# The linear attention of a fused four-stage kernel placed in pairs of blocks with gaps between them

### What does this kernel compute?

```python
x = x + 0.5 * L0_ffn(ln(x))     # 8 experts, one per token, gelu
x = x + L0_attn(ln(x))          # 16 heads, causal softmax
x = x + 0.5 * L0_ffn(ln(x))
x = x + 0.5 * L1_ffn(ln(x))     # 40 experts, 6 per token, 32 of them real, silu
x = x + L1_attn(ln(x))          # linear attention with decay
x = x + 0.5 * L1_ffn(ln(x))
```

```python
q = x @ Wq + bq
k = elu(x @ Wk + bk) + 1.0
v = x @ Wv + bv
def step(mem, qkv):
    q_t, k_t, v_t = qkv
    read = einsum('bd,bde->be', q_t, mem)
    mem = decay * mem + k_t[:, :, None] * v_t[:, None, :]
    return mem, read
out = scan(step, zeros, (q, k, v)) @ Wo + bo

scores = softmax(x @ classifier.T)
topk_idx = top_k(scores + bias, 6)            # weights: scores * 2.5 at these, else 0
for Wgu, Wd, w_e in experts:                  # 32 experts, every token
    gate, up = split(x @ Wgu.T)
    out += w_e[:, None] * (silu(gate) * up @ Wd.T)
```

### Which lines change?

The linear attention of chunk 0 to 7 goes to the blocks 2, 3, 5, 6, 8, 9, 11, 12 instead of 2 to 9. Every engine asks `la_of(m)` which chunk's linear attention, if any, stands in block m, and `la_of(m - 1)` which chunk's residual is still to be added, so all side work follows the list, the order of the layer norms (`count_ln`) too.

```diff
         ACC, MISC = 6, 7
         BLOCKS = 2 * CHUNKS
-        LA_LAG = 2
+        LA_BLOCKS = [2, 3, 5, 6, 8, 9, 11, 12]
         NEXT_LN = {}
...
         def la_of(m):
 
-            return m - LA_LAG if 0 <= m - LA_LAG < CHUNKS else None
+            return LA_BLOCKS.index(m) if m in LA_BLOCKS else None
```

### What did one profiled run look like?

One profiled execution on the slowest core, in us unless ns is written; L12 is line 12 of the kernel. 1 busy time (PEld: TensorE's weight loads), 2 busy tenths in 40 slices (PEclk: granted clock), 3 DMA queues, 4 the chain that ended last, 5 costly groups with the idle time before them and its releaser, 6 DMA issues.

```text
span 1504.3 us, 27335 instructions
## 1 busy us (share of the span) xinstructions
PE 1145.0 (76%) x8964; PEld 669.9 (45%) x8965; DVE 1003.9 (67%) x2407; ACT 668.8 (44%) x1095; POOL 712.0 (47%) x778
## 2 busy tenths in 40 slices
PE   3009983899999986119973998889888988899998
PEld 2007661466666653017651444444444444344443
DVE  6605435788888874505436787778777776888876
ACT  2303330355555553203321655554555555556655
POOL 5652344133333334543345655555555554556665
PEclk9999995899999995559995999999999999999999
DMA  9244002000000000230004543343324433355553
GB/s 215 92 137 83 27 27 60 1 2 0 0 0 0 0 2 0 81 102 21 23 29 109 128 118 79 79 114 92 86 62 104 100 90 83 92 127 123 133 126 97
DMA packets 84918, 106.90 MB, mean 71 GB/s; under 512 B 9806, under 2 KB 48464, under 8 KB 84188
## 3 DMA queue, kind: packets, MB, share of 16 engines
q1 hardware_dynamic: 80220, 96.27, 26.2%
q0 software_dynamic: 4608, 9.48, 1.9%
HBM read 87.82 MB, written 17.90 MB: 70 GB/s over the span
## 4 chain that ended last, share of the span: by engine, by line
PE 40%; issue 24%; POOL 17%; DVE 11%; ACT 4%; DMA 3%; POOLq 1%; SPq 0%; DVEq 0%; ACTq 0%
POOL R L1728 5%; POOL sorted_x L528 5%; POOL R L1082 3%; DVE PS L1172 2%; PE PS L633 2%; PE PS L820 2%; PE PS L840 2%; PE PS L821 2%; PE PS L822 2%; PE PS L841 2%; PE PS L842 2%; PE PS L830 2%; PE PS L832 2%; PE PS L831 2%; PE PS L621 2%
## 5 line engine op out<-in xcount | busy, mean ns | idle before, releaser
L1172 DVE SCALAR_TENSOR_TENSOR PS<-PS,R 128x512 f32<-128x512 f32 x256 | 177.5, 693 | 141.3 <-POOL R L1082 138.3
L1082 POOL TENSOR_TENSOR R<-R,stage_b 128x512 f32<-128x512 f32 x128 | 162.1, 1270 | 174.4 <-ACT R L994 89.9
L994 ACT ACTIVATE R<-PS 128x512 f32<-128x512 f32 x256 | 153.0, 598 | 145.8 <-PE PS L822 138.4
L1082 POOL TENSOR_TENSOR R<-R,V 128x512 f32<-128x512 f32 x128 | 162.6, 1270 | 115.3 <-ACT R L994 78.6
L1001 ACT ACTIVATE R<-PS 128x512 f16<-128x512 f32 x256 | 152.2, 594 | 114.5 <-DVE PS L1172 113.5
L1165 DVE TENSOR_TENSOR R<-PS,R 128x512 f16<-128x512 f32 x256 | 174.0, 680 | 2.2 <-ACT R L1001 1.3
L550 POOL DMA_INDIRECT tokens_y<-R,target x80 | 81.1, 1014 | 141.2 <-ACT R L703 122.2
L1546 ACT ACTIVATE R<-PS 128x768 f32<-128x768 f32 x128 | 103.5, 808 | 53.2 <-PE PS L1429 51.4
L1725 POOL TENSOR_TENSOR carrier<-minus_half 128x1 f32<-128x1 f32 x128 | 25.7, 200 | 210.2 <-ACT R L1546 210.2
L840 PE MATMUL PS<-R,wd_hi 128*128 128x512 f16 x256 | 100.5, 393 | 16.6 <-DVE R L1165 16.6
L606 PE MATMUL PS<-ident,R 128*128 128x128 f16 x80 | 16.7, 243 | 120.4 <-DMA R<-sorted_x 117.4
(11 more groups left out here) (285 smaller groups left out, 3119.0 us busy)
## 6 DMA issues: line engine op xcount, KB each, us to landing
stage_b<-route_w SPq DMA_DIRECT2D x128, 256.0 KB, 4.3
V<-route_w SPq DMA_DIRECT2D x128, 256.0 KB, 4.7
sorted_x<-zeros SPq DMA_DIRECT2D x20, 258.0 KB, 9.2
R<-sorted_x SPq DMA_DIRECT2D x10, 516.0 KB, 6.8
R<-in_w SPq DMA_DIRECT2D x2, 2048.0 KB, 9.4
R<-tokens_y SPq DMA_DIRECT2D x8, 512.0 KB, 6.1
X<-in_x SPq DMA_DIRECT2D x4, 512.0 KB, 4.9
out<-X SPq DMA_DIRECT2D x8, 256.0 KB, 2.3
```

The lines of the kernel that those rows point to most:

```text
L994: act.activation(gate[:, k % 2, :], PS[:, k % 2, :], ACT.Silu, scale=INV_A).then_inc(S("f1_act"), 1)
L1082: g.tensor_tensor(t1[:, k % 2, :], gate[:, k % 2, :], wb[slot // 2][:, slot % 2, k % 2, :], ALU.mult)\
L1172: v.scalar_tensor_tensor(PS[:, 2 + k % 4, :], PS[:, 2 + k % 4, :], INV_A, t1[:, k % 2, :], ALU.mult, ALU.mult)\
```

### What were the times without the change?

| | |
|---|---|
| median of 3 runs | 1507.12 us (1503.7 to 1508.82) |
| the profiled execution | 1506.54 us, span of its trace 1504.3 us |
| busy in the span: TensorE, VectorE | 1145.0 us (76%), 1003.9 us (67%) |
| busy in the span: GpSimd, ScalarE | 712.0 us (47%), 668.8 us (44%) |

### Did it help?

The kernel now needs 0.6% more time.

| | median | range | runs |
|---|---|---|---|
| before | 1507.14 us | 1503.7 to 1509.06 | 6 |
| changed | 1517.03 us | 1512.78 to 1519.55 | 6 |

The changed kernel takes 1.006 of the time before, 95% interval 1.0045 to 1.0076, which is 6.8 to 11.5 us; the medians lie 9.9 us apart. Timed on another occasion it took 1.0054 (1.0037 to 1.0072). The profiled execution is the shortest of the six, 1512.78 us, so its trace shows less than the median: a span of 1510.6 us against 1504.3.

The account below looks back on a forecast made before the run. TensorE was taken to set the stream's pace. Step prices from block 1 to 14 summed to 572.4 us before and 579.0 after, 6.5 us more: forecast 1513.6 us, range 1508.5 to 1519.

Parts of the forecast that it names:

- the price of each kind of block: TensorE's stream, step 7 marks: 48.03 us attention to attention, 44.16 attention without residual, 44.87 residual alone, 37.21 plain.
- the wait of the features in the one residual-only block: Block 10, router matmuls: a wait of 3.4 us with the residual alone, against 1.7 where attention and residual share a block.
- The way to the other side: Block 10's 3.4 us wait does not return; three attention blocks save 1.7 us each: about 1502 us; chance of faster 0.06.
- the wait for the keys: Attention blocks: the wait of 3.64 us stands in block 2 as in the others, so parting attention and residual doesn't mend it.
- The credit: Three steps from a residual-only block to an attention block, each 44.16 - 1.62 = 42.54 us; without the 1.62, 11.4 us more.
- VectorE alone: Residual work at steps 1 to 3 of the block behind, on VectorE, delays the features that the router's matmuls wait for.

### Why was the prediction right about the loss, and where its steps missed?

The main cause: the change leaves the residual of the linear attention alone, without an attention beside it, in four blocks (4, 7, 10, 13; residual-only blocks) where it was alone in one, and in such a block TensorE waits 3.1 to 3.35 us for the router's features, against 1.7 us in a block that also holds the attention. Over the stream the waits for the features grow from 17.6 to 23.1 us, 5.5 of the 6.5 by which all waits of TensorE grow. VectorE computes the residual's statistics and layer-norm coefficients at steps 2 and 3, ahead of the low half of the features at step 4. With these statistics and coefficients moved behind the features in the four blocks, and GpSimd's last step of that layer norm with them, all of the work kept, the kernel took 1507.52 us, 0.9988 of the time before (0.9979 to 0.9998), where the change as it is took 1.006. About three quarters of what its stream gained, 5.5 of 7.1 us, is the change undone; the rest lies in one such block, as the kernel before has one too. With statistics and coefficients left out in the four blocks it took 1504.33 us.

Point by point:

- The prediction read the price of each kind of block from marks of the stream before (48.03 us from one attention block to the next, 44.16 into one with no residual, 44.87 into a residual-only block), counted the kinds after the change, and forecast 6.5 us more, 1513.6. The trace after shows 6.42 us more from block 1 to 14, and in a second trace of the same kernel the stream to block 15 is 6.7 us longer. The timed medians differ by 9.9 us, in an interval of 6.8 to 11.5; 1517.03 is within the range given.
- It took the wait of the features in the one residual-only block for one that returns in each. It did: 3.08, 3.35, 3.35 and 3.35 us. The way to the other side, that block 10 was slow for a reason of its own, fell with that.
- It took the wait for the keys for one that stays. It did, 29.1 us in both.
- One step had its ground wrong, though not its size: the step behind the residual-only block took 35.59 us, 1.62 less than the 37.21 taken for a plain one, and the prediction credited that, with no reason given, to each of the three attention blocks that now stand behind such a block. These 1.62 us are the clock. In the trace before, the four steps from block 10 to 14 wait 2.5 us each, and two of them take 35.5 to 35.6 us at a granted clock of 1.00, two 37.2 at 0.95; one of the two short ones comes three blocks behind the residual (windows of TensorE: us, PE busy, granted clock, DMA share, GB/s):

```profile
1302.06:1337.65 35.59, 33.04 (x169) 1.00 0.53 129
1337.65:1374.86 37.21, 34.72 (x169) 0.95 0.49 121
1374.86:1412.08 37.22, 34.73 (x170) 0.95 0.52 124
1412.08:1447.61 35.53, 33.04 (x170) 1.00 0.54 127
```

  The credit did come back, as clock again: the three steps from a residual-only to an attention block ran at 0.98, 1.00 and 1.00, where the step from block 1 to 2, from which they were priced, ran at 0.95. The second of the three in the changed kernel:

```profile
1148.67:1192.22 43.55, 35.06 (x175) 1.00 0.43 102
```

  and the step from block 1 to 2 before:

```profile
876.84:921.00 44.16, 36.58 (x175) 0.95 0.41 101
```

  They took 43.54, 43.55 and 41.03 us, 42.71 on average, against 42.54 forecast. Why the clock stands high behind such a block is not shown.
- Two terms had no name in the sum. In blocks 4 and 7 the statistics ahead of the linear attention now stand in a block with no attention, and the down product of TensorE waits 0.48 and 1.53 us more for them in each; with these statistics left out there, both waits were gone. That is +3.9 us over the stream. The attention's own turn (the transposes of its input on TensorE) waits less often where no attention block stands ahead: -2.8. Together with +5.5 for the features that is about the 6.5 of the trace. The prices held most of both without naming them: the step from block 1 to 2 has a wait of 1.12 us of the down product at the like place, and each step from one attention block to the next has one of 0.7 for the turn. By TensorE's waits alone, taken from the same steps of the trace before, the same count of kinds gives 3 x (6.99 + 3.85 - 6.09 - 2.49) = 6.8 us: into a residual-only block, into an attention block with no residual, less from one attention block to the next (the mean of seven) and a plain step. That sum needs no credit for the clock.
- That the forecast of 6.5 us came within 0.1 of the trace is luck in part. Both sides of it were high: before, 572.4 us against 570.77 measured, as one of the three plain steps took 35.53 and not 37.21; after, 579.0 against 577.19, mostly as block 4 came 43.31 us behind block 3 and not 44.87, with a wait of 3.08 us and the clock at 1.00 behind it.
- It named VectorE alone as the engine that is late. GpSimd has a share: in a residual-only block three of VectorE's seven small coefficient instructions last 0.97 to 1.25 us, until a GpSimd instruction on the residual stream or the routing weights ends. In a block with the attention two do, and the seven take 2.65 us instead of 3.7 to 3.85, which is most of the 1.4 to 1.7 us between the two waits. With GpSimd's residual work moved from steps 2 and 4 to 8 and 10 of the residual-only blocks the waits there fell to 1.13 and 2.55 us and the kernel took 1509.97 us, 1.0007 of before (0.9994 to 1.0021); part of that gain is clock (0.97 granted over the stream against 0.96), as all waits together fell by 2.4 us only. The Trainium skill ("SBUF — State Buffer", section "Who interferes with whom") says that a VectorE instruction with two inputs in SBUF contends with a GpSimd instruction that reads SBUF, and that the one issued later blocks. The trace agrees for two of the three held in block 10, the sums of the statistics, which read two tensors in SBUF, start 0.05 and 0.06 us behind a GpSimd instruction and end within 0.04 us of it; VectorE's low half of h, the input of the down product, with one of its inputs in PSUM, lasts 0.67 to 0.69 us throughout the stream. The third one held (the mean, 1.19 us) reads a single tensor, so the two inputs are not what it shares with the others; what holds it is not shown.

The cost goes by the number of residual-only blocks and not by the number of free blocks: with the attention in blocks 2 to 7, 11 and 12, which leaves as many blocks free but in one gap, and two residual-only blocks instead of four, the kernel took 1.0011 of before (1.0 to 1.0023).

What stays open: the traces show 6.5 us, the medians 9.5 and 9.9. Both traces are of executions below the median, the second 2 us longer than the first ahead of the stream and not in it; no slower execution was traced. Likewise the first statistics cost 3.9 us of waits in the trace, but leaving them out in blocks 4 and 7 moved the time only from 1.006 to 1.0045, in intervals that overlap.

### What carries over to other kernels?

When side work is spread over the blocks of a stream, price the kinds of block, not the work: read from one mark per block what each neighbourhood costs (with the attention, with its residual, with both, with neither), and count the kinds after the move. Two pieces of side work in one block can be cheaper than in two (here 1.7 us of wait for the features with both, 3.1 to 3.35 with the residual alone); where they must part, the order in the block that is left is set anew, with what TensorE waits for ahead of what only a later layer needs. A difference between two marks is a price only after the granted clock of both stretches has been compared. Here the waits alone, counted by kind, gave 6.8 us where 6.5 were measured, with no correction for the clock.

### What did the runs show of the hardware that was not expected?

- Of the 3.84 us that VectorE's seven instructions on 4 elements a partition took in block 10, 3.4 were three that ended with a GpSimd instruction: 1.24, 1.00 and 1.19 us, where the same three lines last 0.15 to 0.17 in an attention block of the kernel before, in a pause of GpSimd. There two others are held (1.12 and 0.97 us); in the traces of both kernels every such group of seven in the stream has at least one held.
- TensorE's clock behind the wait of 3.35 us. It had run dense matmuls, then stood idle for the wait; the first matmuls of 512 columns behind it start 0.43 us apart (block 10), twice the 0.21 of later ones, which are the levels of 1.2 and 2.4 GHz. The stretch from the wait to step 7, changed kernel, blocks 4, 7, 10 and 13 (windows, all engines; the granted clock stands behind POOL):

```profile
1003.30:1011.38 8.08, 8.08 (x49) 3.88 (x49) 6.32 (x14) 6.01 (x9) 3.74 (x4) 1.00 0.34 88
1139.29:1148.67 9.38, 9.38 (x48) 4.27 (x49) 6.34 (x14) 6.00 (x9) 3.72 (x4) 0.85 0.25 67
1275.37:1284.97 9.60, 9.60 (x48) 4.32 (x49) 6.34 (x14) 6.00 (x9) 3.71 (x4) 0.83 0.31 80
1408.87:1418.28 9.41, 9.41 (x48) 4.27 (x49) 6.34 (x14) 6.00 (x9) 3.71 (x4) 0.84 0.27 66
```

  The same work takes 8.08 us at full clock and 9.4 to 9.6 where the clock fell, 1.3 to 1.5 us on top of the wait. With the statistics left out, behind waits of 0.24 us, all four took 8.08 or 8.09 at 1.00. It isn't the wait's length alone: behind 3.08 us the clock held in this trace and fell in the second (9.63 us at 0.83), and behind 3.35 us it held once, with the attention in blocks 2 to 7, 11 and 12 (block 8, 8.08 us at 1.00). The Trainium skill ("TensorE: Matmul & The Clock Gate", "Part 1: The HAM clock gate") says that the default is the lower clock, that activity releases it, and that the count of slow matmuls varies from run to run; the traces agree with the last, with 0.83 and 1.00 behind like waits.
- These losses behind the waits do not show in the balance: the stretch grew by 6.46 us and the waits by 6.5, so the stream gained as much elsewhere at the higher clock. The steps behind the residual-only blocks, at 0.98 to 1.00, are among the places; how much of it lies there was not worked out.
